# Who splits the spectral filters of the first image: GpSimd, or ScalarE and VectorE between the slots of a pass

## The edit

ScalarE now makes the high parts of image 0 (`high_filters`) and VectorE the low ones (`low_filters`), each as a track of its own on the slots of pass 1 (`AT_SPLIT`; VectorE one slot later). What is left of the tracks when the pass ends goes on, as the filter's products do, among the parts of image 1's rest. GpSimd keeps the high parts of image 1, and its square roots of the normalisations. In pass 1 ScalarE no longer takes over two rows of four in the slots 100 to 104 and 120 to 124; VectorE writes those sums.

```diff
-HELPED_ROWS = ["000000000100100010001201211", "100000322203311000002000200"]
+HELPED_ROWS = ["000000000100100010001201211", "100000322203311000000000000"]
...
-POOL_SPLIT = [sum(CONV_AT[2 * j] <= NS + ln["turn"] for j in range(2 * NK)) for ln in LAST_CHAIN[0]] + [2 * NK]
+AT_SPLIT = [AT_U + 1, AT_U + 2] + [CONV_AT[2 * j - 3] + 1 for j in range(2, 2 * NK)]
...
                     pool.tensor_copy(hi, toep[:, j % FILTS, :, 0:cols]).then_inc(split_hi.s, 1)
-                    if d == NI - 1: continue
-                    W(pool, split_hi, j + 1, d)
-                    pool.tensor_tensor(lo, toep[:, j % FILTS, :, 0:cols], hi, ALU.subtract).then_inc(split.s, 1)
-            def last():
-
-                done = POOL_SPLIT
-                split_filters(0, range(0, done[0]))
-                for k in range(3):
-                    root(lnv, lns, k + 1, NI - 1)
-                    split_filters(0, range(done[k], done[k + 1]))
-                split_filters(NI - 1, range(2 * NK))
             tail_filters()
             root(lnv0, lns0, 1, 0)
-            for k in range(3): root(lnv, lns, k + 1, 0)
-            last()
+            for d in range(NI):
+                for k in range(3): root(lnv, lns, k + 1, d)
+            split_filters(NI - 1)
...
+            def high_filters(d):
+
+                for j in range(2 * NK):
+                    yield AT_SPLIT[j]
+                    cols = HALVES[j // NK][0][1] + 1
+                    W(act, filt_in[j % FILTS], 16 * (j // FILTS + 1), d)
+                    W(act, pC, 2 * (j - SPLITS) + 2, d)
+                    act.activation(toep_hi[:, j % SPLITS, :, 0:cols], toep[:, j % FILTS, :, 0:cols], ACT.Copy).then_inc(split_hi.s, 1)
...
-                overlapped = [] if b == 0 else [spectral(b - 1)]
+                overlapped = [] if b == 0 else [high_filters(b - 1), spectral(b - 1)]
...
-            def low_filters(d, js):
+            def low_filters(d, js, ats=None):
                 for j in js:
+                    if ats: yield ats[j] + 1
                     cols = HALVES[j // NK][0][1] + 1
                     W(dve, split_hi, j + 1, d)
                     dve.tensor_tensor(toep_lo[:, j % SPLITS, :, 0:cols], toep[:, j % FILTS, :, 0:cols], toep_hi[:, j % SPLITS, :, 0:cols], ALU.subtract).then_inc(split.s, 1)
...
-                overlapped = [] if b == 0 else [spectral_out(b - 1)]
+                overlapped = [] if b == 0 else [low_filters(b - 1, range(2 * NK), AT_SPLIT), spectral_out(b - 1)]
```

More of the change, by code:

```diff
@@ L1017, in root, with split_filters @@
                 pool.tensor_tensor(rstd[:, :], var[:, :], half7[:, :], ALU.pow).then_inc(done.s, 1)
-            def split_filters(d, js):
-                for j in js:
+            def split_filters(d):
+                for j in range(2 * NK):
                     half, n = divmod(2 * j, 2 * NK)
@@ L1801, in last @@
                 run([last_evacs(NI - 1)] + [soft_rest(blk, NI - 1, tok2[:, 1]) for blk in REST] + [after(NI - 1, NI, 1)] + left, alone)
-                low_filters(NI - 1, range(NK + 1))
+                for _ in low_filters(NI - 1, range(NK + 1)): pass
                 add_spectral(NI - 1, 0)
-                low_filters(NI - 1, range(NK + 1, 2 * NK))
+                for _ in low_filters(NI - 1, range(NK + 1, 2 * NK)): pass
                 add_spectral(NI - 1, 1)
```

## The computation

```python
# layer 2: scores of all pairs of tokens (T = 784)
Wi = jnp.einsum('bnd,ed->bne', B, W)
scores = jnp.einsum('d,bijd->bij', v, jnp.tanh(Wi[:, None, :, :] + Wi[:, :, None, :]))
attn = jax.nn.softmax(scores, axis=-1)
...
# layer 3: causal convolution of the tokens with each filter, then a 128 x 128 mix
U_plus, U_minus = _stu_conv(phi, u, PADDED_SL)
out = jnp.einsum('btkd,k,kde->bte', U_plus, s, Mpp)
out = out + jnp.einsum('btkd,k,kde->bte', U_minus, s, Mpm)
```

## The kernel as it stood

| what | value |
|---|---|
| time, median of 3 runs | 1700.03 us (1683.0, 1700.03, 1759.98) |
| the profiled execution: time / span | 1683.68 us / 1682.0 us |
| TensorE, VectorE, ScalarE, GpSimd busy | 1509.5, 1406.2, 1378.5, 170.2 us |
| first convolution product of image 0 | about 1260 us |
| pass 1's last slot | about 1420 us |
| leftover filters of image 0 end / filters of image 1 begin | about 1506 / 1540 us |
| GpSimd's casts to the high part (L1026), both images | 64, 77.5 us, the longest 11.37 us |
| GpSimd's subtractions for the low part (L1030), image 0 | 32, 1.0 to 2.1 us each |
| VectorE's subtractions for the low part (L1754), image 1 | 32, 24.7 us |

### Profiler output for the unedited kernel

One profiled execution on the slowest core, in us unless ns is written; L12 is line 12 of the kernel. 1 busy time (PEld: TensorE's weight loads), 2 busy tenths in 40 slices (PEclk: granted clock), 3 DMA queues, 4 the chain that ended last, 5 costly groups with the idle time before them and its releaser, 6 DMA issues. The chain is left out here.

```text
span 1682.0 us, 37272 instructions; the slowest of 8 cores (1674.5 to 1682.0 us)
## 1 busy us (share of the span) xinstructions
PE 1509.5 (90%) x16116; PEld 956.6 (57%) x16116; DVE 1406.2 (84%) x2637; ACT 1378.5 (82%) x1091; POOL 170.2 (10%) x145
## 2 busy tenths in 40 slices
PE   5999999999999999994788888678889989997998
PEld 2575775564567757771233333233456557886888
DVE  7999999999999999979999899998979798453211
ACT  7999999999999999946999999899999886221223
POOL 2020000000000000002000000000014642221111
PEclk9999999999999999997999999898989999997999
DMA  4000000000000000001222221100001112331445
GB/s 116 2 2 2 2 2 2 2 2 2 2 2 2 2 2 2 2 1 33 57 59 63 77 76 38 36 1 1 2 23 53 52 39 59 99 110 40 124 121 148
DMA packets 71603, 61.22 MB, mean 36 GB/s; under 512 B 6664, under 2 KB 66192, under 8 KB 71440
## 3 DMA queue, kind: packets, MB, share of 16 engines
q1 hardware_dynamic: 71440, 58.83, 12.5%
HBM read 49.62 MB, written 9.19 MB: 35 GB/s over the span
## 5 line engine op out<-in xcount | busy, mean ns | idle before, releaser
L320 PE MATMUL c_acc<-c_ring,c_onehot 128*32 128x378 f32 (+3 forms) x8928 | 709.7, 479 | 14.3 <-DVE c_ring L602 7.9
L382 ACT ACTIVATE c_ring<-c_xn,c_w_neg 128x1458 f32<-128x1458 f32 (+2 forms) x466 | 687.2, 1576 | 25.5 <-PE c_acc L320 23.3
L610 DVE TENSOR_SCALAR c_ring<-c_xn,c_w 128x1458 f32<-128x1458 f32 (+2 forms) x650 | 597.5, 991 | 21.6 <-PE c_acc L320 20.7
L320 PEld LDWEIGHTS c_acc<-c_ring,c_onehot 128*32 128x32 f32 x8928 | 456.7, 110 | 266.5 <-issue 74.3
L1442 ACT ACTIVATE t_ring<-t_ring 128x2736 f32<-128x2736 f32 (+39 forms) x270 | 496.4, 1884 | 36.1 <-DVE t_ring L1787 32.4
L1787 DVE TENSOR_SCALAR t_ring<-proj 128x524 f32<-128x524 f32 (+55 forms) x1130 | 457.0, 477 | 19.5 <-PE t_psS L1317 16.7
L1317 PE MATMUL t_psS<-t_ring,vhot 128*32 128x144 f32 (+39 forms) x4608 | 316.4, 407 | 95.9 <-ACT t_ring L1442 60.6
L1317 PEld LDWEIGHTS t_psS<-t_ring,vhot 128*32 128x32 f32 x4608 | 120.4, 112 | 303.1 <-issue 149.9
L1425 ACT ACTIVATE t_filter_work<-t_psC,sg 128x392 f32<-128x392 f32 x128 | 74.7, 585 | 164.4 <-PE t_psC L1272 104.3
L1272 PE MATMUL t_psC<-t_toep_lo,t_U_hi 128*128 128x392 f32 (+1 forms) x320 | 115.8, 362 | 7.1 <-POOL t_toep_lo L1030 3.7
L1284 PE MATMUL t_psZ<-t_filter_work 128*128 128x98 f32 (+2 forms) x512 | 111.8, 362 | 9.5 <-ACT t_filter_work L1425 9.4
(11 more groups left out here) (358 smaller groups left out, 847.7 us busy)
## 6 DMA issues: line engine op xcount, KB each, us to landing
t_filter_work<-in_toep_dram SPq DMA_DIRECT2D x32, 393.0 KB, 3.4
t_filter_work<-mix_scratch SPq DMA_DIRECT2D x64, 192.0 KB, 2.5
mix_scratch<-t_filter_work SPq DMA_DIRECT2D x32, 256.0 KB, 2.4
t_filter_work<-in_toep_dram SPq DMA_DIRECT2D x32, 197.0 KB, 3.0
t_filter_work<-in_mp_dram SPq DMA_DIRECT2D x16, 256.0 KB, 3.4
t_filter_work<-in_mm_dram SPq DMA_DIRECT2D x16, 256.0 KB, 3.5
t_filter_work<-mix_scratch SPq DMA_DIRECT2D x64, 64.0 KB, 2.0
c_xin<-in_x_dram SPq DMA_DIRECT2D x1, 784.0 KB, 7.3
```

The costliest lines, as they stand in the source:

```text
L320: mm = pe.matmul(plane(acc[32 * g:32 * g + 32, ch, 0:HALF])[:, top - ROWS * h:end - ROWS * h, x0:x1], onehot[:, 31 - r:63 - r], ring[:, s ...
L382: act.activation(packed(ring[:, s % RING, g, :], where), window(xn, tap, where), ACT.Relu, bias=w0_neg[:, tap, 4 * r + g:4 * r + g + 1]).t ...
L610: dve.tensor_scalar(packed(ring[:, s % RING, g, :], inside(tap)), window(xn, tap, inside(tap)), w0[:, tap, 4 * r + g:4 * r + g + 1], 0.0, ...
```

## Expected

TensorE bounds the slots, leaving at most some 13 us of waits; 8.5 us of the jam and a few smaller waits, less 3 us, give about 7 us from 1683 us: 1677 us, range 1659 to 1700.

## On the chip

The edit cost 0.68% of the run time.

In the first comparison the kernel after took 1695.1 us (median of 4, lowest 1694.13) beside 1691.85 us (lowest 1683.0) for the kernel before: ratio 1.0068, 95% interval 1.0039 to 1.0097, slower, by less than 2%. Timed once more, beside other executions of the kernel before, the same kernel took 1678.82 us (median of 12, lowest 1677.75) beside 1683.77 us (median of 23): ratio 0.9959, interval 0.9923 to 0.9996. These numbers can't be understood without one fact of the executions: in all four of this kernel in the first comparison some pairs of cores show a lower mean granted clock of TensorE and end some 16 us or more later than the rest, while in the second comparison this was so in 2 of its 12, and in 9 of the 23 of the kernel before.

What follows compares the result with a forecast made beforehand.

Steps and rivals of the forecast that it cites:

- TensorE sets the pace in the slots: Second image's score slots: TensorE busy 55.45 of 60 us, so only waits can be won, some 13 us over 180 us.
- ScalarE's 7 idle us in 60: In the slots: ScalarE's idle time holds 16 casts of at most 938 ns, 15 us, less a few us for rows.
- GpSimd's splits cost VectorE 29 us in the slots: In the slots: about 1.8 us per filter, 29 us for 16, balancing VectorE's 16 us of subtractions and 8 of sums.
- one group of four sums, taken times 16: In the slots: sums of 448 elements take 878 ns each against 424 for 400 elements, about 1.8 us per filter.
- The jam of 8.5 us: In the slots: VectorE idle 8.5 us ahead of the 400-element sums, taken as caused by a late GpSimd cast.
- The 16 narrow filters: At the end of the first image's filters: they cost the second image's chain 1 to 3 us.
- The strongest way to a slower time: VectorE's queue stops for ScalarE's cast, which stops for TensorE's last filter product: 0.8 us at each of 32 filters, 1702 us.
- The sum from 1683 us: Whole kernel: 8.5 us of the jam and a few smaller waits, less 3 us, about 7 us from the undisturbed 1683.

## Afterwards

### Why the prediction was wrong in its sign, and where it was right

**The main cause of the measured outcome.** The prediction was 1677 us, 6 us less than before; measured were 1695.1 us and a ratio of 1.0068. What made it slower was TensorE's granted clock in the last stage, the second image's spectral filters. On six of eight cores it stood at 0.81, on cores 0 and 1 until the end, and that stage took 152.7 us from its first to its last filter product (core 1, the slowest); on the other two, running the same program in the same execution, it stood at 1.00 and the stage took 134.5 us (core 3), against 133.4 us before. Core 1 ended at 1692.3 us, core 3 at 1673.7, and up to the start of the stage the two lay within 0.2 us of each other. Timed again, the same kernel took 1677.8 to 1679.4 us in 10 of 12 executions, with a median of 1678.6 us, where the undisturbed executions of the kernel before beside it have one of 1683.0 us: the change itself makes the kernel 4.4 us faster (14 such executions at 1681.7 to 1684.5 us, and no overlap). The 1.0068 measured the clock of those executions; one of the four was traced, and of the other three the mean clocks say so, 0.959 and lower on the late cores and 0.971 and more on the rest.

0.81 is neither of the two levels of 1.2 and 2.4 GHz (0.50 and 1.00 in the rows). The Trainium skill, TensorE: Matmul & The Clock Gate, section Seeing it yourself, describes a third, a peak-current limit at 13/16 of the clock that takes the whole die once three of its cores run dense products, and holds while the load lasts. The level agrees, 0.81 in the rows. The rest agrees in part: cores 4 to 7, one whole die, fell from 1.00 to 0.81 within the same microsecond, near 1493, with TensorE busy without a gap since 1484; but cores 0 and 1 had it and cores 2 and 3 of the same die had not, on cores 4 to 7 it lifted at 1650 to 1655 with the products going on, and 10 of 12 later executions of the same program show no sign of it. That it is this limit is likely from the level, not shown. What sends cores into it is open. The falls to half clock are not enough, since a kernel with such falls (only the narrow filters moved) showed no low core in four executions; nor were the filters' values shown to matter. That this condition met all of the first four executions and then 2 of 12 is stated, not explained; the kernel before had it in 14 of 36 later ones. The chip of the first comparison is not on record and may have been another.

**The prediction, point by point.**
- *TensorE sets the pace in the slots and only waits can be won, at most 13 us.* Right in the main. TensorE went from 55.4 to 59.7 busy us in 60, and the slots ended 13.9 us sooner (1418.1 to 1404.2 us, core 3). ScalarE's 7 idle us in 60, which were to hold the casts, shrank to 0.4; two more of its rows of sums left the last slot where it was, so it was not what held the slots up there. The bound was drawn from the idle share; as the gaps closed, the granted clock of the stage rose as well, from 0.94 to 0.99 over 1237 to 1405 on core 3, which let the gain reach it.
- *GpSimd's splits cost VectorE 29 us in the slots, which pays for what it takes over.* Right in kind, too large in size. VectorE's busy time over the whole kernel stayed at 1406 us with 52 instructions more, and its longest sum fell from 2,083 to 497 ns (core 3). But 372 sums beside the wide filters took 136.4 us before and 117.2 us with GpSimd's splits gone and the rows unmoved, so the cost there was 19 us, a third less than what one group of four sums, taken times 16, had given; the 16 subtractions took 15.5 us and the 20 sums about 6. The Trainium skill, SBUF — State Buffer, section Who interferes with whom, states that VectorE and GpSimd lock a shared pair of ports against each other for whole instructions; the trace agrees, with the 2,083 ns, a sum of some 0.45 us held up beside a subtraction of 1.9 us. The cast of 11.37 us goes further, as it outlasted not one instruction of VectorE but the rest of a string of 42.
- *The jam of 8.5 us was a late GpSimd cast, and with a few small waits it is all there is to win.* The cause was right, the size low: the slots gave 13.9 us. Moving two rows of sums from ScalarE to VectorE (slots 100 to 104 and 120 to 124) had no part in it; with them alone put back, the last slot stood at 1404.4 us.
- *The 16 narrow filters, split for the most part after the slots, cost the second image's chain 1 to 3 us.* This term of the sum was mis-sized: they cost about 9 us. The prediction gave no working for it; the instructions run 0.57 us each on VectorE, and what counts is what they wait for. VectorE stood 19.0 us, in eight places, before ScalarE's casts, with the expert sums of the second image queued behind. With the narrow filters alone moved, the last stage started 9.0 us later than before (1545.6 against 1536.6 us); with them alone put back on GpSimd, it started at 1524.7 us and not at 1532.8, and the two executions without a low clock took 1670.9 and 1671.4 us, a ratio of 0.9926. Behind the second root TensorE ran out of filter products for 3.46 us, and half clock followed for some 3.5 us, at most 1.7 us of the 9 by our estimate; with the narrow filters on GpSimd filter products filled that gap.
- *The strongest way to a slower time: VectorE's queue stands before ScalarE's cast, 0.8 us at each of 32 filters, 1702 us.* The mechanism was there, and it cost the chain something only at the narrow filters; it gave back about 9 of the 13.9 us rather than outweighing them.
- *The sum from 1683 us.* Slots 13.9 less 10.1 behind them, less 1.1 for a last stage of 134.5 us, is 2.7 us on core 3; measured between the medians are 4.4 us. That these executions lie within 2 us of the 1677 us is in part luck: the gain was put at some 10 us and the loss at 3, both too low, and the errors cancelled. The step that failed against the outcome is the term put at nothing: it counted from 1683 us with the clock of the last stage taken for granted, though the kernel before had shown 1700.03 us among its own three times, 17 us above the lowest. The runs showed a clock of 0.81 in its place, 18.2 us on the last stage.

### What to carry to other kernels

When work moves from a side engine into the queues of two engines that a chain runs through, price it by what stands behind it while it waits, in each stage by itself: between the slots it cost nothing that showed, behind them 16 splits of half a microsecond cost the chain about 9 us, and half of the change was worth more than the whole (12 us and 4.4 us, at an undisturbed clock). An engine that looks idle and harmless, as GpSimd did with 170 us, can hold up others: its splits in the slots cost VectorE 19 us and the chain 13.9 us, so its work is worth moving where VectorE is busy without a break. And before an effect of under one per cent is put down to a change, look at span and granted clock of every core: two sorts of core in one execution of one program say that the clock was measured too.

### What the runs showed of the hardware that was not expected

- A third level of the granted clock, 0.81. On cores 4 to 7 it came near 1493, straight from 1.00 and within one microsecond on all four, gave way to half clock twice, and lifted at 1650 to 1655, in the same dense stage; on cores 0 and 1 it came at 1546, in place of 1.00 after a stretch at half clock, and held to the end. In all executions listed by core the two cores of a pair (0 and 1, 2 and 3, and so on) are low together or not at all. It cost core 1 18.2 us in a stage of 134.5.
- A GpSimd cast of 0.83 us is not let in between the instructions of an unbroken string of VectorE's sums: one took 11.37 us, to 0.7 us behind the end of the string. Two others, of 4.62 and 4.63 us, ended at 1270.2 and 1297.8, also 0.7 us behind the end of a string.
